# An attention output chain in 32-column matmuls, with chunks divided in pairs and another bank order

## What was changed

The turns of the output chain and the projection go through `quarters` (four matmuls of 32 columns, each at its own column block) in place of a 128-column transpose or matmul; the transposes become float32 matmuls with the identity as the moving operand. The turn of the maxima is two such blocks of 32 columns: `mparts` is padded with zeros from 48 to 64 columns, and the bank holds float32 in place of bfloat16. Where a batch follows, VectorE takes reciprocals and products of two chunks in one instruction. The first four tiles of a batch's maxima (units 12 and 13) alternate between banks 1 and 0; `STEADY` and `NEXT` put other numbers of tiles in the units.

```diff
--- before.py
+++ after.py
@@ -76,7 +76,7 @@
         v_s = [sb(f"v_s{i}", [P, CH, VW]) for i in range(2)]
         probs = sb("probs", [P, CH, QUAD, SEQ])
         mx, mr = sb("mx", [P, CH, HEADS]), sb("mr", [P, CH, HEADS])
-        mparts = sb("mparts", [P, CH, SPLITS * HEADS], BF16)
+        mparts = sb("mparts", [P, CH, 2 * 32], BF16)
         mT = sb("mT", [SPLITS * HEADS, SEQ], BF16)
         ot = sb("ot", [P, HEADS // QUAD // 2, SEQ])
         rden, att = sb("rden", [P, CH, HEADS]), sb("att", [P, CH, D])
@@ -131,7 +131,7 @@
         psV = ctx.enter_context(nc.psum_tensor("psV", [P, 512], F32))
         psX = ctx.enter_context(nc.psum_tensor("psX", [P, 512], F32))
         max_banks = [psM[:, 0, :], psM[:, 1, :], psX[:, :]]
-        psMT = psX[:, 0:256].bitcast(BF16)
+        psMT = psX[:, :]
 
 
         stack_d = nc.dram_tensor("stack_rows", [2, 2, HEADS, STACK, SEQ], BF16, kind="Internal").ap()
@@ -251,8 +251,8 @@
         LEAD = QUAD * CH
 
         FIRST = (5, 5, 6, 5, 5, 6, 5, 5, 6, 5, 5, 6)
-        STEADY = (4, 3, 3, 4, 3, 5, 4, 5, 4, 5, 4, 4)
-        NEXT = (2, 5, 5, 4)
+        STEADY = (4, 3, 3, 5, 4, 5, 4, 4, 4, 4, 4, 4)
+        NEXT = (2, 4, 5, 5)
         CHAINED = range(1, 5)
         SPREAD = {0: (0, 0), 2: (1, 2), 3: (1, 2), 4: (1, 2), 5: (2, 3), 6: (2, 4)}
         assert sum(FIRST) == 4 * HEADS and sum(STEADY) == 4 * HEADS - LEAD and sum(NEXT) == LEAD
@@ -268,8 +268,8 @@
 
         def max_bank(g, i):
 
-            if g >= 2 and i < NEXT[0]:
-                return i % 2
+            if g >= 2 and i < QUAD:
+                return 1 - i % 2
             for u in CHAINED if g >= 2 else ():
                 _, first, last = max_stream(g - 1, u)
                 if first <= i < last:
@@ -930,7 +930,10 @@
                         pe.wait_ge(s_res, AHEAD + b)
                     settle(pe)
                     for c in range(CH):
-                        mm = pe.transpose(psMT[0:SPLITS * HEADS, c * P:(c + 1) * P], mparts[:, c, :], ident_b[:, :])
+                        for n in range(2):
+                            mm = pe.matmul(psMT[32 * n:32 * (n + 1), c * P:(c + 1) * P],
+                                           mparts[:, c, 32 * n:32 * (n + 1)], ident_b[:, :], start=True, stop=True,
+                                           tile_position=(0, 32 * n))
                     mm.then_inc(s_mt, 1)
                 elif kind in ("out0", "out1", "out2", "out3"):
                     c = int(kind[3])
@@ -947,16 +950,17 @@
                         pe.wait_ge(s_res, AHEAD + b)
                     dst = turned_out(b, c)
                     for q in range(HEADS // QUAD // 2):
-                        mm = pe.transpose(dst[:, q * P:(q + 1) * P], ot[:, q, c * P:(c + 1) * P], ident_s[:, :])
+                        mm = quarters(dst[:, q * P:(q + 1) * P], ot[:, q, c * P:(c + 1) * P], ident_s[:, :])
                     mm.then_inc(s_outt, 1)
                 elif kind == "att_turn":
                     pe.wait_ge(s_norm, CH * (b + 1))
-                    turn_rows(out_bank(b), att, s_att)
+                    for c in range(CH):
+                        mm = quarters(out_bank(b)[:, c * P:(c + 1) * P], att[:, c, :], ident_s[:, :])
+                    mm.then_inc(s_att, 1)
                 elif kind == "wo":
                     pe.wait_ge(s_attT, b + 1)
                     for c in range(CH):
-                        mm = pe.matmul(out_bank(b)[:, c * P:(c + 1) * P], attT[:, c * P:(c + 1) * P], wo_s[:, :],
-                                       start=True, stop=True)
+                        mm = quarters(out_bank(b)[:, c * P:(c + 1) * P], attT[:, c * P:(c + 1) * P], wo_s[:, :])
                     mm.then_inc(s_wo, 1)
                 else:
                     n, w = PER * (b - MOE0) + t, w_e[t % WBUFS]
@@ -1007,7 +1011,7 @@
                         mm.then_inc(s_ym, 1)
 
             pe.wait_ge(s_const, CONSTANTS)
-            pe.wait_ge(s_gpad, 1)
+            pe.wait_ge(s_gpad, 2)
             pe.wait_ge(s_xn, 1)
             def run_up(kind, g):
                 if kind == "turn":
@@ -1183,14 +1187,25 @@
                 elif kind in ("out0", "out1", "out2", "out3"):
                     c = int(kind[3])
                     src = turned_out(b, c)[:, 0:2 * P].rearrange("p (h e) -> p h e", e=SECOND)
-                    dve.wait_ge(s_outt, CH * b + (c // 2 * 2 + 2 if has_next(b) else c + 1))
-
-                    dve.reciprocal(rden[:, c, :], src[:, :, HD]).then_inc(s_rd, 1)
+                    first = c
+                    if has_next(b):
+                        if c % 2 == 0:
+                            return
+                        src = psX[:, :].rearrange("p (c h e) -> p c h e", c=2, e=SECOND)
+                        first = c - 1
+                    else:
+                        src = src[:, None, :, :]
+                    n = c + 1 - first
+                    dve.wait_ge(s_outt, CH * b + c + 1)
+
+                    dve.reciprocal(rden[:, first:c + 1, :], src[:, :, :, HD]).then_inc(s_rd, n)
                     dve.wait_ge(s_rd, CH * b + c + 1)
-                    if b == 0 and c == 0:
+                    if b == 0 and first == 0:
                         dve.wait_ge(s_park_v[2], 16 * 5)
-                    dve.tensor_tensor(att[:, c, :].rearrange("p (h e) -> p h e", e=HD), src[:, :, 0:HD],
-                                      rden[:, c, :, None].to_broadcast([P, HEADS, HD]), ALU.mult).then_inc(s_norm, 1)
+                    dve.tensor_tensor(att[:, first:c + 1, :].rearrange("p c (h e) -> p c h e", e=HD),
+                                      src[:, :, :, 0:HD],
+                                      rden[:, first:c + 1, :, None].to_broadcast([P, n, HEADS, HD]),
+                                      ALU.mult).then_inc(s_norm, n)
                 elif kind == "wo":
                     dve.wait_ge(s_wo, b + 1)
                     dve.wait_ge(s_xb, b + 1)
@@ -1300,6 +1315,7 @@
                 ins.then_inc(s_etile, 1)
 
             dve.memset(gw_s[:, NE:32], 0.0).then_inc(s_gpad, 1)
+            dve.memset(mparts[:, :, SPLITS * HEADS:], 0.0).then_inc(s_gpad, 1)
             statistics(0)
             normalise(0)
             dve.wait_ge(s_const, CONSTANTS)
```

## The computation

```python
xn = _layernorm(x)
# attention
qkv = (xn @ Wqkv.T + bqkv).reshape(b, n, H, -1).transpose(0, 2, 1, 3)
q, k, v = jnp.split(qkv, 3, axis=-1)
attn = softmax(einsum('bhqd,bhkd->bhqk', q, k) / scale)
out = einsum('bhqk,bhkd->bhqd', attn, v).transpose(0, 2, 1, 3).reshape(b, n, -1)
attention = out @ Wo.T + bo
# experts: top 2 of 8 by the softmax of the gate
h = gelu(einsum('bse,neh->bsnh', xn, w1) + b1)
h = gelu(einsum('bsnh,nhk->bsnk', h, w2) + b2)
expert_out = einsum('bsnh,nhe->bsne', h, w3) + b3
x = x + attention + sum over the chosen two of gate * expert_out
```

## The kernel as it stood

| | |
|---|---|
| time, median of 3 runs | 1160.52 us (1157.43 to 1161.83) |
| the profiled execution | 1158.09 us, span 1156.2 us |
| TensorE matmul busy | 1094.6 us, 95% of the span |
| VectorE busy | 817.8 us, 71% |
| ScalarE busy | 706.7 us, 61% |
| GpSimd busy | 533.1 us, 46% |
| chain that ended last | TensorE 83%, VectorE 12%, ScalarE 2% |

### Its profile

The page is one execution under the profiler, slowest core; times in us unless marked ns, Lnnn a source line. Parts: engine busy times, 40 slices in busy tenths (PEclk is TensorE's granted clock), DMA queues, the critical chain, the costliest instruction groups (busy, mean ns, idle before and its releaser), DMA issues.

```text
span 1156.2 us, 30616 instructions
## 1 busy us (share of the span) xinstructions
PE 1094.6 (95%) x12514; PEld 581.9 (50%) x12514; DVE 817.8 (71%) x1611; ACT 706.7 (61%) x928; POOL 533.1 (46%) x637
## 2 busy tenths in 40 slices
PE   3898899989999999999999999999999999999997
PEld 2434233333443458899988974434344343443432
DVE  7887999989999952222222239899998999999920
ACT  2534566656677654444444456677766776667686
POOL 2332887785778400000000008567676765764523
PEclk9899899989999999999999999999999999999998
DMA  5786336536375767778888752736537365364110
GB/s 169 239 288 233 100 97 207 171 108 199 79 231 158 211 191 224 234 234 234 229 229 234 232 156 72 205 82 208 169 94 219 108 189 159 101 197 96 42 34 20
DMA packets 134832, 193.14 MB, mean 167 GB/s; under 512 B 13718, under 2 KB 107766, under 8 KB 134646
## 3 DMA queue, kind: packets, MB, share of 16 engines
q1 hardware_dynamic: 125990, 173.35, 50.5%
q0 software_dynamic: 8704, 17.84, 5.3%
HBM read 118.69 MB, written 72.35 MB: 165 GB/s over the span
## 4 chain that ended last, share of the span: by engine, by line
PE 83%; DVE 12%; ACT 2%; DMA 1%; issue 1%; SPq 1%; ACTq 0%
PE psS L881 17%; PE psV L918 17%; PE psM L881 14%; PE psS L992 11%; DVE mx L1162 7%; PE psS L1005 5%; PE psS L981 5%; PE psX L881 5%; DVE xn L1154 2%; PE psX L950 2%; PE psX L958 1%; PE psS L973 1%; ACT probs L852 1%; DVE stats L1135 1%; PE psV L1034 1%
## 5 line engine op out<-in xcount | busy, mean ns | idle before, releaser
L852 ACT ACTIVATE probs<-psS 128x1024 f32<-128x1024 f32 x512 | 503.4, 1022 | 217.2 <-PE psS L881 215.9
L1162 DVE TENSOR_REDUCE mx<-psM 128x1 f32<-128x512 f32 x758 | 493.8, 684 | 38.9 <-PE psM L881 31.6
L881 PE MATMUL psS<-qstack,kstack 75*32 75x512 bf16 x4096 | 312.8, 382 | 2.0 <-ACT probs L852 1.7
L881 PE MATMUL psM<-kstack,qstack 72*32 72x512 bf16 x3032 | 282.6, 385 | 26.6 <-DVE mx L1162 21.3
L656 POOL DMA_INDIRECT w_e<-slot_outs,slots x128 | 121.9, 953 | 364.2 <-ACT probs L852 335.9
L918 PE MATMUL psV<-probs,v_s 128*32 128x512 f32 x2048 | 266.6, 596 | 0.6 <-ACT probs L852 0.6
L1162 DVE TENSOR_REDUCE mx<-psX 128x1 f32<-128x512 f32 x266 | 182.0, 684 | 16.6 <-PE psX L881 13.4
L881 PEld LDWEIGHTS psM<-kstack,qstack 72*32 72x32 bf16 x3032 | 80.7, 95 | 213.5 <-DVE mx L1162 135.5
L881 PEld LDWEIGHTS psS<-qstack,kstack 75*32 75x32 bf16 x4096 | 101.9, 97 | 107.7 <-ACT probs L852 14.6
L992 PE MATMUL psS<-h,w_e 128*128 128x256 f32 x576 | 148.1, 380 | 0.6 <-ACT h L787 0.6
L1216 DVE TENSOR_TENSOR ys<-psS,w_e 128x256 f32<-128x256 f32 x72 | 30.6, 425 | 159.5 <-PE psS L1005 159.5
(11 more groups left out here) (176 smaller groups left out, 804.0 us busy)
## 6 DMA issues: line engine op xcount, KB each, us to landing
w_e<-in_wall SPq DMA_DIRECT2D x72, 578.0 KB, 4.1
stack_rows<-parts SPq DMA_DIRECT2D x90, 384.0 KB
qstack<-stack_rows SPq DMA_DIRECT2D x64, 288.0 KB
kstack<-stack_rows SPq DMA_DIRECT2D x64, 288.0 KB
xs<-slot_rows SPq DMA_DIRECT2D x72, 128.0 KB, 3.9
slot_outs<-ys SPq DMA_DIRECT2D x72, 128.0 KB, 4.0
qk_f<-qk_rows SPq DMA_DIRECT2D x13, 512.0 KB
xn<-in_x SPq DMA_DIRECT2D x8, 512.0 KB, 5.8
```

Source lines behind the costliest of these rows:

```text
L852: act.activation(probs[:, u % CH, 2 * half:2 * half + 2, :], psS[:, 2 * half:2 * half + 2, :], ACT.Exp, scale=SCALE).then_inc(s_exp, 1)
L881: mm = pe.matmul(dst[32 * n:32 * (n + 1), :], lhsT[:, 32 * n:32 * (n + 1)], rhs, start=True, stop=True, tile_position=(0, 32 * n))
L1162: dve.reduce_max(mx[:, i % CH, col:col + 1], max_banks[max_bank(g, i)], AX.X).then_inc(s_mx, 1)
```

## Timing with the edit

Slower: a run takes 0.51% more time than it did.

The kernel after takes 1166.38 us (median of 8 runs, 1163.02 to 1169.21), the kernel before 1160.19 us (median of 8, 1157.43 to 1162.54): a ratio of 1.0051, 95% interval 1.0033 to 1.0070. It is slower, by 6 us (0.5%). The profiled execution took 1164.35 us, its span 1162.4 us for 1156.2 us before.

A forecast was written before the change was run, and what follows sets the result against it. TensorE was taken to set the pace, VectorE close behind. Per batch, +0.55 us of TensorE work, -0.8 in unit 12 and -0.3 from pair division gave about -0.55 us, over 15 batches 8 us: 1152 us, range 1141 to 1167.

The forecast's parts named there:

- the side that was held least likely: Whole kernel: slower, chance 0.20, against 0.53 for faster by over 0.5% and 0.27 for within.
- The form of 32 columns: TensorE, per batch: two pair turns and attention rows' turn +0.3 us each, projection -0.2, maxima's turn -0.15; sum +0.55 us.
- the step that work added to TensorE costs its length: Where the change acts, TensorE sets the pace: added work costs nearly its full length; a vanished wait on VectorE gains.
- Unit 12: Tiles start on a free bank and avoid the third for four tiles, removing TensorE's 0.83 us and VectorE's 0.59: -0.8 us.
- Division in pairs: VectorE, per batch: two reciprocals and two multiplications fewer, partly paid back; -0.5 us, of which perhaps 0.3 shows.
- The way to the other side that was named: Weight loads and switches limit sets (+0.8 us a batch), unit 12's wait only moves to its second tile: +12 us, 1172 us.

## Afterwards

### Why the prediction was wrong

The forecast was 1152 us (1141 to 1167), faster by 8 us, from -0.55 us a batch; the time was 1166.38 us, slower by 6, just inside the range but on the side that was held least likely. **The main cause is the new distribution of the tiles of the maxima over the units of a batch, for which the forecast had no term: it costs 0.98 us a batch.** With the old counts put back in units 0 to 11 (and GpSimd's bias addition held back, which alone changed nothing: 1164.87 us on the kernel after, 1159.75 us on the kernel before) the kernel took 1147.78 us, 1% faster than the kernel before, and a batch 46.50 us in place of 47.50. The runs give the sum in three steps, in us for a batch that no collision lengthens:

| kernel | batch | step |
|---|---|---|
| before | 47.30 | |
| with the 32-column form alone | 47.79 | +0.49 |
| with form, pairs, new banks and new `NEXT`, but the `STEADY` of before | 46.51 | -1.28 |
| the kernel after (new `STEADY` as well) | 47.49 | +0.98 |

- **What the counts do.** In units 1 to 4 the output chain holds the third bank, psX, and leaves two for the tiles; the new counts put one tile more into unit 3 and one into unit 4, and take them from units 7 and 9. In unit 3 TensorE waits 0.55 us until VectorE, which has just divided a turned pair, frees a bank. And unit 5 then begins with the third bank, which the projection has just filled and VectorE has still to read: 0.74 us of wait, where the kernel before had none. Against these 1.29 us stand 0.22 us that the shorter units give back beyond their two tiles, and 0.08 us elsewhere in the chain, so the 0.98 us is accounted for. A kernel that shifted the order of the banks behind the output chain cut the second wait to 0.05 us, though its own order lost as much elsewhere (1166.42 us).
- **The form of 32 columns, forecast at +0.55 us a batch, all of it work of TensorE**, measured +0.49 alone; with it alone the kernel took 1172.26 us. The size came out right by luck, since the way there was wrong: TensorE's own work fell by 0.14 us, and 0.64 us of waits came on top. A pair's turn rose by 0.18 us from start to start (0.69 to 0.87), not 0.3, three times a batch; the projection fell by 0.31 (1.18 to 0.87), and the turn of the maxima by 0.37, because it runs between the score tiles (0.45 to 0.08). But VectorE gets the turned chunks later and frees a bank later (+0.12), and it copies the turned maxima from float32 in 0.67 us in place of 0.42, so that TensorE's wait behind that turn grows from 0.24 to 0.76 us (+0.52). So the step that work added to TensorE costs its length, and work taken away gives it back, failed too.
- **The two need each other.** With the new counts kept and the old form put back (the bias addition held back) the kernel took 1154.11 us: the two waits of the counts are then 0.41 and 0.51 us. Undoing either part makes the change a gain.
- **Unit 12, forecast at -0.8 us** for a wait that goes away when the tiles start on a free bank, was right: with the old form it measured 12.20 to 11.41 us over the four steps from one values matmul to the next in which the maxima are split and turned, -0.79; with the new form -1.18 us (12.36 to 11.18), where the shorter turn of the maxima is probably no longer waited away. The new banks and `NEXT` act there together; no run parts them.
- **Division in pairs, forecast at -0.3 us**: one reciprocal and one product of 0.36 and 0.43 us replace 0.25 and 0.29 twice, but only some 0.12 us of it shows (3.68 to 3.56 us from the third to the fourth values matmul of a batch). No run tried it alone.
- **The way to the other side that was named**, weight loads limiting the sets at 1.09 us for four and unit 12's wait moving to its second tile, did not happen: four sets (a set is four matmuls of 32 columns, one for each column block) take 0.87 us, no more than one set of values matmuls with as many moving columns (0.86 us), and of unit 12's wait of 0.83 us only 0.27 us moved to the second tile.

Set against the forecast of -0.55 us a batch, the counts add 0.98 and the pairs 0.18, while unit 12 gave 0.38 and the form 0.06 more than forecast: together some +0.2 us, as measured.

Over 15 batches that is some 3 of the 6 us. The rest, in the profiled execution, is collisions of a GpSimd addition with the split of the maxima on VectorE (told at the end) and a longer last batch but one (44.53 for 42.60 us), less a shorter start. Removing the collisions did not lower the time against the kernel before, and putting the old counts or the old form back won more by the medians (17 and 11 us) than by the batches (some 15 and 6 us). So how the 6 us divide beyond the batches, and what else varies from run to run, stays open; that counts and form each cost time stands on the batches and on the medians alike.

### What to carry to other kernels

Where two engines pass a few banks to and fro, the number of tiles in a unit also fixes which bank comes next: before such counts are changed, write down for each unit the first bank and who read it last. A change of several parts is summed part by part, with a term for every line of the diff, constants too. The work of the pacing engine alone doesn't price a new form: ask when its result is there, and what the receiver then holds back.

### What the runs showed of the hardware that was not expected

GpSimd's addition holds up small VectorE instructions. In the profile after, the split's instruction of 0.23 us took 1.98 us beside an addition of 1.28 us and ended 0.09 us after it; two others, of 0.20 us, took 1.87 and 1.31 us and ended 0.06 us after theirs. With the addition moved away none took over 0.44 us. The Trainium skill, GPSIMD Engine Reference, section Specifications, says that GpSimd shares its SBUF interfaces with VectorE and contends with instructions of two SBUF inputs or in a two-port mode; the trace agrees, as the 1.98 us instruction has two such inputs. The other two have one such input, and no view here shows in which mode they ran.

TensorE's granted clock fell behind that stall. Busy time in three stretches, after (length, PE, PEld, DVE, ACT, POOL, PEclk, DMA share, GB/s):

```profile
1009.00:1013.00 4.00, 2.39 (x36) 0.65 (x24) 3.86 (x7) 1.94 (x2) 2.98 (x3) 1.00 0.19 49
1014.00:1018.00 4.00, 4.00 (x42) 2.48 (x38) 2.70 (x6) 1.86 (x2) 1.56 (x2) 0.57 0.11 30
1018.00:1022.00 4.00, 4.00 (x70) 2.50 (x66) 3.94 (x7) 2.92 (x4) 1.63 (x3) 1.00 0.76 212
```

TensorE stood idle for 1.56 us up to 1013.04, and from 1014 to 1018 us the clock was 0.57 on the mean, that is mostly at the lower of its two levels (1.2 GHz); the batch lost 3.2 us to a stall of 1.8 us. Not every such stall does this: behind an idle stretch of 1.48 us up to 211.81 in the same profile the clock stayed at 1.00.

A 128-column matmul behind 32-column sets starts about 0.1 us late, a set of the same form at once. Before, the set at 929.52 takes 0.22 us and the transpose starts at 929.84 (first two lines); after, the set at 930.14 is followed at 930.36 (last two):

```profile
929.52 0.39 PE L881 MATMUL psM<-kstack,qstack 72*32 72x512 bf16 x4
929.84 0.66 PE L950 MATMUL psX<-ident_s,ot 128*128 128x128 f32 x4
...
930.14 0.39 PE L881 MATMUL psM<-kstack,qstack 72*32 72x512 bf16 x4
930.36 1.05 PE L881 MATMUL psX<-ident_s,ot 128*32 128x128 f32 x32
```

The Trainium skill, TensorEngine Tiling (Array Packing), section Key Properties, says that a change of the tiling mode drains the engine; the trace agrees, with a gap of 0.1 us. The Trainium skill says on the same page, section Restrictions, that column tiling rules out the transpose mode of float32. No run here tries such a transpose; what the turn of a pair costs is 0.87 us as matmuls of 32 columns, and 0.69 us, gap included, as transposes of 128.
